# Unread matmuls around the turns of the weight maxima and ahead of the last batch's gates

## The edit

`keep_busy` takes a bank. 36 unread matmuls into bank 7 are put ahead of the first gate of batch 15; 9 and 10 are put around the turn of the feed-forward maxima; and the three groups ahead of the first z grow from 2, 3 and 8 to 5, 8 and 13. Each reads the identity as 128 x 256 float16 words.

```diff
-        def keep_busy(t, n, sem, value):
+        def keep_busy(t, n, sem, value, bank=5):
 
             t.wait_ge(sem, value)
             words = ident[:, :].bitcast(f16)
             for _ in range(n):
-                t.engine.matmul(ps[:, 5, 0:256], words[:, 0:128], words[:, :], start=True, stop=True)
+                t.engine.matmul(ps[:, bank, 0:256], words[:, 0:128], words[:, :], start=True, stop=True)
@@
             project_v(t, 15, 1, (x1_done, 122), (x1_done, 124))
             gate_up(t, 14, 1, 5, 2, (silu_done, 178), (hmul_done, 178), three)
+            keep_busy(t, 36, ol_done[1], 32, 7)
             gate_up(t, 15, 0, 0, 6, (ol_done[0], 32), (ol_done[1], 32), three)
@@
             c_product(t)
             A_product(t)
-            keep_busy(t, 2, const_done, 3)
+            keep_busy(t, 5, const_done, 3)
             turn_max(t, 0, 2, pb_, 2)
-            keep_busy(t, 3, const_done, 3)
+            keep_busy(t, 8, const_done, 3)
             spread_powers(t, 0, 2, pb_, 1)
-            keep_busy(t, 8, const_done, 3)
+            keep_busy(t, 13, const_done, 3)
             project_z(t, 0, 0, 0, (w_lo, 1), (w_lo, 1))
@@
             project_z(t, 1, 0, 2, (exp_done, 4), (exp_done, 4))
+            keep_busy(t, 9, exp_done, 5)
             turn_max(t, 2, 5, OB[1], 5, (exp_done, 6))
+            keep_busy(t, 10, exp_done, 5)
             spread_powers(t, 2, 5, OB[1], 2)
             score(t, 0, 7, 4, (exp_done, 5), (exp_done, 5))
```

## The computation

```python
x = L0_attn_t
x = x + _layernorm(_L0_attn_ref(_layernorm(x), L0_attn_W_qkv, L0_attn_b_qkv))
x = x + _layernorm(_L0_ffn_ref(_layernorm(x), L0_ffn_w_gate, L0_ffn_w_up, L0_ffn_w_down))
# attention: softmax(Q K^T / sqrt(256)) V, with Q, K, V = t W^T + b
# feed-forward: silu(x wg^T) * (x wu^T), then wd^T; weights are int32 / 127
```

## The kernel as it stood

| | |
|---|---|
| median of 3 runs | 1379.21 us (1378.7 to 1379.24) |
| profiled execution | 1381.24 us, its span 1379.5 us |
| mean granted TensorE clock | 0.993 |
| PE busy | 1351.6 us, 98%, 7369 matmul instructions |
| PEld / DVE / ACT / POOL busy | 52% / 65% / 64% / 60% |
| chain that ended last | PE 90%, DVE 3%, issue 2%, POOL 1%, SP queue 1%, DMA 1% |

### Its profile

The page is one execution under the profiler, slowest core; times in us unless marked ns, Lnnn a source line. Parts: engine busy times, 40 slices in busy tenths (PEclk is TensorE's granted clock), DMA queues, the critical chain, the costliest instruction groups (busy, mean ns, idle before and its releaser), DMA issues.

```text
span 1379.5 us, 22293 instructions
## 1 busy us (share of the span) xinstructions
PE 1351.6 (98%) x7369; PEld 723.5 (52%) x7369; DVE 897.8 (65%) x2160; ACT 877.6 (64%) x1373; POOL 823.2 (60%) x1002
## 2 busy tenths in 40 slices
PE   8898999999999999999999999999999999999987
PEld 4354555554555545555554555545555555555544
DVE  6776666766657666666666657667666666647565
ACT  4657575675766567575675767567575774756544
POOL 2668376483846658376484756748376484745544
PEclk9999999999999999999999999999999999999999
DMA  7987392753827456373753836447383663716311
GB/s 198 189 170 161 54 165 68 133 133 70 160 78 136 109 101 137 92 153 70 134 142 70 160 78 126 119 96 142 84 155 77 122 139 83 132 60 117 92 39 48
DMA packets 437176, 158.29 MB, mean 115 GB/s; under 512 B 418113, under 2 KB 420417, under 8 KB 437058
## 3 DMA queue, kind: packets, MB, share of 16 engines
q1 hardware_dynamic: 436272, 156.03, 54.5%
q10 hardware_dynamic: 786, 0.79, 0.2%
HBM read 36.70 MB, written 16.78 MB: 39 GB/s over the span
## 4 chain that ended last, share of the span: by engine, by line
PE 90%; DVE 3%; issue 2%; POOL 1%; SPq 1%; DMA 1%; ACT 1%; ACTq 0%; POOLq 0%
PE S L710 90%; DMA yTl<-yl 1%; SPq L245 1%; DVE mxs L613 1%; DVE S L642 1%; DVE st L651 0%; POOL rs L293 0%; PE S L729 0%; POOL Pl L338 0%; POOL yl L365 0%; DVE st L669 0%; DVE X L664 0%; SPq L226 0%; SPq L251 0%; DVE hf L679 0%
## 5 line engine op out<-in xcount | busy, mean ns | idle before, releaser
L438 ACT ACTIVATE P<-S,nmx,sc 128x1024 f32<-128x1024 f32 x128 | 153.7, 1201 | 287.0 <-DVE nmx L617 286.9
L613 DVE TENSOR_REDUCE mxs<-S 128x1 f32<-128x1024 f32 x128 | 156.1, 1220 | 126.7 <-PE S L710 126.3
L679 DVE SCALAR_TENSOR_TENSOR hf<-S,sc,hf 128x512 f32<-128x512 f32 x192 | 141.9, 746 | 140.8 <-ACT hf L473 133.8
L338 POOL TENSOR_TENSOR Pl<-P,Ph 128x1024 f16<-128x1024 f32 x96 | 204.4, 2130 | 38.6 <-issue 26.4
L710 PE MATMUL S<-xTh,zTh 128*128 128x512 f16 x512 | 195.2, 381 | 4.5 <-ACT P L438 2.2
L710 PE MATMUL S<-PTh,xh 128*128 128x512 f16 x512 | 194.4, 380 | 1.0 <-DVE hf L679 1.0
L710 PE MATMUL S<-xTl,zTh 128*128 128x512 f16 x512 | 195.2, 381 | 0.0
L710 PE MATMUL S<-xTh,zTl 128*128 128x512 f16 x512 | 195.2, 381 | 0.0
L710 PE MATMUL S<-PTl,xh 128*128 128x512 f16 x512 | 194.4, 380 | 0.0
L710 PE MATMUL S<-PTh,xl 128*128 128x512 f16 x512 | 194.2, 379 | 0.0
L289 POOL TENSOR_SCALAR rs<-mv,sc 128x2 f32<-128x2 f32 (+1 forms) x96 | 35.2, 366 | 233.2 <-DVE mv L655 191.7
(11 more groups left out here) (115 smaller groups left out, 2463.6 us busy)
## 6 DMA issues: line engine op xcount, KB each, us to landing
xs<-in_L_attn_t SPq DMA_DIRECT2D x32, 512.0 KB, 5.4
X<-in_L_attn_t SPq DMA_DIRECT2D x32, 512.0 KB, 4.5
out_x<-X SPq DMA_DIRECT2D x64, 256.0 KB, 2.9
PTh<-Ph SPq DMA_TRANSPOSE x128, 3.2
PTl<-Pl SPq DMA_TRANSPOSE x128, 3.2
hTh<-in_L_attn_W_qkv ACTq DMA_DIRECT2D x1, 768.0 KB, 7.1
hTl<-in_L_ffn_w_gate SPq DMA_DIRECT2D x1, 768.0 KB, 7.2
hTh<-in_L_ffn_w_up SPq DMA_DIRECT2D x1, 768.0 KB, 9.0
```

Of the source, the lines that this page charges most:

```text
L338: p.engine.tensor_tensor(out=Pl[:, m % 3, :], in0=P[:, m % 2, :], in1=Ph[:, m % 3, :], op=ALU.subtract).then_inc(pl_vector if i in PL_ON_V ...
L438: a.engine.activation(P[:, m % 2, :], ps[:, bank:bank + 2, :].rearrange("p a n -> p (a n)"), ACT.Exp, bias=nmx[:, c:c + 1], scale=sS, accu ...
L613: v.engine.tensor_reduce(mxs[:, c:c + 1], ps[:, bank:bank + 2, :].rearrange("p a n -> p (a n)"), axis=AX.X, op=ALU.max, negate=True).then_ ...
L679: v.engine.scalar_tensor_tensor(out=hf[:, n % 3, :], in0=ps[:, bank + 1, :], scalar=sc2[:, 4:5], in1=hf[:, n % 3, :], op0=ALU.mult, op1=AL ...
```

## Measured

The edit hardly moved the run time (-0.2%).

The kernel with the change takes 1376.58 us (median of 22 runs, 1375.0 to 1379.13) against 1379.05 us before (22 runs, 1376.55 to 1381.67): a ratio of 0.998, 95% interval [0.9973, 0.9986], so 2.5 us faster. The profiled execution took 1376.6 us (span 1374.7 us); that of the kernel before took 1381.24 us (span 1379.5 us). The two profiles differ by 4.6 us where the medians differ by 2.5, and that gap is what most of the experiments are about.

What follows compares the result with a forecast made beforehand. TensorE was taken to bound the kernel almost everywhere, with the granted clock as what could be won. Kept gains of 2.6, 2.2 and 0.5 us sum to 5.3: 1379.2 - 5.3 = 1373.9 us, between 1371.8 and 1377.0.

Steps and rivals of the forecast that it cites:

- The second turn: Around the second turn of the maxima, 9 and 10 unread matmuls keep the clock up: -3.0 us, 2.6 kept.
- The last batch's gates: Ahead of the last batch's first gate, 36 unread matmuls fill the wait and avoid slow matmuls: -2.4 us, 2.2 kept.
- The start: At the first z, about four slow matmuls regain full clock: -0.8 us at most, 0.5 kept.
- The feared way to end slower: Clock falls despite filling; the 36 delay gates 3.6 us, the 13 delay z 0.6: 1383.4 us; chance of slower 0.05.

## Review

### Why the prediction's gain came out high by a factor of two, with the time inside its range

The forecast was 1373.9 us, 5.3 us less than the median of 1379.2; measured were 1376.58 us, 2.5 us less, near the upper end of the stated range of 1371.8 to 1377.0 us. The medians stand as 0.9982 to 1, just inside the 0.2% that the forecast gave a chance of 0.10, and the interval of the ratio, [0.9973, 0.9986], reaches to both sides of 0.2%.

**The main cause of the outcome.** The change removes stretches at half clock, but the kernel before has them in full in few of its executions. Over its 70 runs beside the experiments (31, 29 and 10 of the unchanged program profiled again), the mean granted clock and the time go together: 8 runs at 0.993 took 1381.0 to 1381.6 us, 44 at 0.996 or 0.997 took 1378.7 us in the mean, 9 at 0.998 took 1376.9. The changed kernel was at 0.998 or 0.999 in 32 of 33 runs; all 33 took 1376.5 us in the mean. So it brings nearly every execution to about where the best of the kernel before already were: 4.9 us below the mean of the dearest kind (1381.4 us), 2.5 us below the median. The profile that the forecast was made from was of the dearest kind (1381.24 us at 0.993), while the median beside it was 1379.21. The Trainium skill, "TensorE: Matmul & The Clock Gate", section "What's actually happening", states that the same kernel measures different numbers of slow matmuls at its start from run to run. The traces agree: with the start not filled, the first 12 matmuls of the first z took 3.4 to 3.5 us in four profiles and 2.75 us in the fifth. The same holds later in the kernel: the 228 matmuls after the second spread took 47.16 us in one profile of the unchanged program and 44.21 us in the other.

The two pieces of TensorE's work that the filling shortens show it, each with the same matmuls in all profiles:

| kernel profiled | 228 matmuls after the second spread, us | 192 matmuls from the last batch's first gate, us |
|---|---|---|
| before | 47.16 | 33.79 |
| before, a second time | 44.21 | 33.07 |
| only the turn's gaps filled | 44.21 (filled) | 33.07 |
| only the gap ahead of the gates filled | 45.49 | 31.39 (filled) |
| only the start filled | 44.21 | 33.07 |
| the start filled by 512-column matmuls | 45.60 | 33.81 |
| turn and gates filled | 44.21 (filled) | 31.39 (filled) |
| the change, and a second time | 44.21, 44.21 (filled) | 31.39, 31.39 (filled) |

**The second turn: right mechanism, size off by more than two.** Matmuls that nobody reads were to fill the idle time around the turn of the feed-forward maxima. The forecast took 3.0 us from one profile and kept 2.6. Filled, the piece takes 44.21 us in all four profiles. Unfilled it took 47.16, 44.21, 45.49, 44.21 and 45.60, 45.33 in the mean, so the filling is worth 1.1 us on the average of five executions, which is few, and 2.95 in the one that was read. The 9 and 10 matmuls hold nothing up: from the turn to the first matmul behind the spread it takes 2.42 us with them and 2.41 without, in an execution that kept its clock. With them alone the kernel took 1379.2 us against 1378.9, a ratio of 0.9998 [0.9989, 1.0008].

**The last batch's gates: right, and nearly the size.** Here 36 such matmuls fill the wait for the transposed y. The forecast was 2.4 us, of which it kept 2.2. The 36 matmuls started 4.19 us ahead of the gate and took 4.09, with no delay. Unfilled, each of the five profiles lost something there: 33.79, 33.07, 33.07, 33.07 and 33.81, 33.36 in the mean, against 31.39, so 2.0 us. Alone they gave 1377.8 us, 1.0 us less than before, with a ratio of 0.9993 [0.9983, 1.0002] that holds both 2.0 us and nearly nothing.

**The start: a gain of 0.5 us was forecast, the local sum is a loss.** The first z did run at full clock, and its first 12 matmuls did take 0.7 us less (2.75 against 3.48 us). But the 13 more matmuls in TensorE's program moved its instruction packets (queue q8 of the profile, 16 KB each): the first came at 18 to 20 us instead of 26 to 28, while the last transposed half of x was in flight, and that landed in 4.8 us instead of 3.2; z then waited 1.3 to 1.4 us for it. ("Runtime: NRT & Kernel Launch" of the Trainium skill, section "Instruction fetch mechanics", states that a sequencer refills its instructions in 16 KiB blocks by a DMA queue of its own, at a cost mostly hidden. The profile has the packets, 61 on q8 with 1.00 MB; here the cost was not hidden.) From the first spread to the first score it takes 9.2 us in the three profiles with the enlarged groups. Without them it took 8.8, 8.7, 8.9 and 8.9, and 8.1 in an execution whose clock did not fall there: 8.7 in the mean, so the groups cost about 0.5 us: 0.4 us where the clock would have fallen, 1.1 us where it would not. Filled for the same time by 13 matmuls of 512 columns, with no more instructions than before, it took 8.1 us and the transpose landed in 3.3. The enlarged groups alone made the kernel slower, 1381.0 against 1378.9 us, ratio 1.0014 [1.0005, 1.0024]; the 512-column ones showed no loss, and no gain either, 1379.15 us, ratio 1.0 [0.9992, 1.0009]. These two intervals still share a little, so the evidence that it is the packet is the landing of the transpose, not the totals.

**The sum.** Averages over the profiles in place of one profile give -1.1 - 2.0 + 0.5 = -2.6 us, and -2.5 was measured. That agreement is partly luck, since the same prices miss two of the four kernels that have a part of the change. With turn and gates filled they say 3.1 us less, and the interval of that kernel reaches from 2.6 us less to 0.7 more; for the start alone they say 0.5 us more, and the interval is 0.7 to 3.3 us more. The step that failed is the reading of a single profile as the usual execution: what it showed was taken off a median of other executions. Taken off its own time it comes near the measured 1376.6 us, 1381.24 - 5.3 = 1375.9, though with errors that in part cancel: between the two profiles the two pieces gave 5.35 us where 4.8 was kept, and the start lost 0.35 where 0.5 was to be won. The feared way to end slower, a clock that falls in spite of the filling so that the 36 hold up the gates, occurred in none of the four profiles that have the 36.

**What stays open.** The parts don't add up in the totals as they do in the traces. Without the start groups the other two gave 1379.05 us (12 runs, 1374.6 to 1381.0). Filling two places did not keep the clock up: it was at 0.998 or more in 9 of 70 runs of the kernel before, in 1 of 10 with the turn filled, 3 of 10 with the gates, 1 of 10 with the start (2 of 11 by 512-column matmuls), 3 of 12 with turn and gates, and in 32 of 33 with all three. So the start groups, a loss by the local sum, may be needed for the gain; what steadies the clock when all three are there was not found.

The slow stretches that no part of the change covers explain some of this. The clock also fell somewhere in 102 to 111 us in five of the nine profiles. From the first gate of batch 0 (106 to 110 us) to the 196 matmuls that begin at 1277 to 1280 us it takes 1171.9 us in the mean of those five and 1170.6 in that of the other four. The profiled execution with turn and gates filled is 3.0 us longer than that of the whole change: 1.1 us less at the start, 2.2 more in this long middle part, 1.7 more in the last down projection, where the clock fell too (6.43 us in place of 4.76 for its 42 matmuls), and 0.3 more ahead of the first spread. Two of the 12 runs of that kernel kept a clock of 0.999 and took 1374.6 and 1375.2 us, against 1376.1 us in the mean of the 23 runs of the whole change at 0.999: by these two runs the start groups cost about 1 us where the clock holds.

The 2 us that the start groups cost alone are placed in one profile only. Against the second profile of the kernel before it was 3.2 us longer: 0.2 us ahead of the first spread, 0.5 from there to the first score, 1.6 at the first gate of batch 0, which waited 3.31 us instead of 1.72 for a transpose that landed in 4.8 us with an instruction packet in 105 to 106 us, and 0.9 behind it, where the clock fell to 0.50. Whether this is so in each execution was not tried.

### What to carry to other kernels

When a profiled execution is slower than the median of the runs, what it shows of the clock is not the usual case: price a filling by the average over several executions. The difference between the median and the fastest run is a quick guess; here it is 1379.05 - 1376.55 = 2.5 us, about the whole gain, but one agreement does not prove it. Where the time varies with the clock, record the clock of every run and count the runs that keep it: here only the three fillings together did. Fill a gap with few wide matmuls rather than many narrow ones, because added instructions move the later instruction packets, and one of them among transposes that TensorE waits for made it wait 1.3 to 1.4 us here. A filling that is released early and ends before the wait it covers, like the 36 here, delayed nothing in four profiles, in all of which the clock held there.

### What the runs showed of the hardware that was not expected

- The same idle pattern around the second turn led to half clock in three of the five profiles that leave it unfilled, and to none in two. Slow stretches also appeared where none was seen before: in 102 to 107 us in four kernels (12 matmuls of a score took 4.3 to 4.5 us instead of 2.78), in 108 to 110 us in a fifth, and at 1365 us in one. The changed kernel's second profile had one at 102 us: it was 0.8 us ahead of the first there, 0.4 behind at 133 us and 0.1 behind at the end. Of the 1.7 us that the 12 matmuls lost, waits for transposes took up about half.
- One 16 KB instruction packet in flight with a DMA transpose: at the first z the last transposed half landed in 4.8 us against 3.1 to 3.3, in all three profiles that had the packet there, and in none of the six that did not. Over the whole kernel the nine profiles show the same: 415 transposes in whose first 3 us an instruction packet started landed in 4.4 us (median), the 2993 without one in 3.2 us. With at most two other transposes in flight it is 4.2 us (188 of them, two thirds over 3.8) against 3.2 us (1429, one in a hundred over 3.8). Since each profile has 61 such packets, the place of one can be moved, but not removed.
